# Kernel study: a first chunk worked in token halves, constants on another queue, activations that preload tables, later transposes, and separate x and result slots

### What is the reference?

```python
xn = layernorm(x)                                # 16 x 2048 tokens, D = 1024
# s: attention, 16 heads of 64; keys and values from a strided convolution
q = xn @ q_w.T + q_b
xd = depthwise_conv(xn, conv_w, stride=2, width=3) + conv_b      # 1024 keys
k, v = xd @ k_w.T + k_b, xd @ v_w.T + v_b
s = softmax(q k^T / 8) v @ out_w.T + out_b
# g: every one of 8 experts is computed for every token and scaled by one gate
h = gelu(xn @ w1[e] + b1[e])                     # hidden width 2048
y = sum_e (h @ w2[e] + b2[e])
g = y * norm_g                                   # from softmax of the RMS-normed logits
```

### What was edited?

- Start: layer norm, transposes and layer 1 of chunk 0 are done in two halves of 512 tokens; all eight slices of W1 come first on POOL's queue; the other four tiles are transposed behind the first four groups. The first Gelu waits for `b1` alone, and the per-channel constants are loaded from ACT's queue.
- `preload`: an activation on one element whose result nobody reads, with the function that is used next: Exp behind the Gelus of a chunk, Gelu at a chunk's end.
- Transposes of the next tokens stand behind layer-2 groups 3, 7, 11 and 15 instead of 2, 6, 10 and 14.
- The result goes to two slots of its own (`og`) instead of into x's slot. x's slot is free for the next load when the last addition has read it, and no longer when the result is stored. `mv` and `rstd` hold eight tiles.

The core of the diff (declarations of tiles and semaphores left out):

```diff
                             in_=d_x[T * 128:(T + 1) * 128, :]).then_inc(s_x0[T], 16)
-            e.dma_start(out=b1[:, :, :],
-                        in_=d_b1.rearrange("p (c e) -> p c e", e=NE)).then_inc(s_cst, 16)
-            e.dma_start(out=cw[:, :, :],
-                        in_=d_cw.rearrange("p (c t) -> p c t", t=3)).then_inc(s_cst, 16)
-            for dst, src in [(qb, d_qb), (kb, d_kb), (vb, d_vb), (cb, d_cb)]:
-                e.dma_start(out=dst[:, :], in_=src[:, :]).then_inc(s_cst, 16)
...
             e.dma_start(out=obc.rearrange("p a b -> p (a b)")[:, :],
-                        in_=d_ob[0, :].partition_broadcast(128)).then_inc(s_cst, 16)
+                        in_=d_ob[0, :].partition_broadcast(128)).then_inc(s_obl, 16)
...
             def final(f):
...
                 e.dma_start(out=d_out[r0:r0 + 128, dh * 512:(dh + 1) * 512],
-                            in_=xt[:, f % 4, :]).then_inc(s_st[f % 4], 16)
+                            in_=og[:, f % 2, :]).then_inc(s_st[f % 2], 16)
...
             def xr_load(f):
...
                 if f >= 4:
-                    e.wait_ge(s_st[f % 4], 16 * (f // 4))
+                    e.wait_ge(s_fc, f - 3)
...
                         if T % 8 < 2 and p > 0:
-                            for s in range(4):
-                                e.wait_ge(s_st[s], 16 * 4 * p)
+                            e.wait_ge(s_fc, 16 * p)
...
                             xr_load(f + 4)
-            for s in range(4):
-                e.wait_ge(s_st[s], 16 * 4 * NPASS)
+            for s in range(2):
+                e.wait_ge(s_st[s], 16 * 8 * NPASS)
...
         def _(e):
...
             e.dma_start(out=ident[:, :], in_=d_ident[:, :]).then_inc(s_id, 16)
-            w1_load(0, 0)
-            w1_load(0, 1)
+            for u in range(8):
+                w1_load(0, u)
...
             e.dma_start(out=gw[:, :, :], in_=d_gw.rearrange("p (c e) -> p c e", e=NE)).then_inc(s_gw, 16)
-            for u in range(2, 8):
-                w1_load(0, u)
...
                     if gc + 1 < NGC:
-                        e.wait_ge(s_l1, 16 * gc + 2 * u + 2)
+                        e.wait_ge(s_l1, 16 * gc + 2 * u + 2 if gc else 9 + u)
...
 
-            for T in range(8):
+            for T in range(4):
...
                 for i in range(16):
-                    u, ts = i // 2, i % 2
+                    u, ts = (i // 2, i % 2) if gc else (i % 8, i // 8)
...
                         e.wait_ge(s_w1[u], 16 * (gc + 1))
-                    if gc == 0 and i < 2:
-                        e.wait_ge(s_xe, 4 * (i + 1))
+                    if gc == 0 and i % 8 == 0:
+                        e.wait_ge(s_xe, 4 * (i // 8 + 1))
...
                             mm.then_inc(s_l1, 1)
+                            if gc == 0 and i < 4:
+                                transposes(4 + i)
...
                             values(k0 + i - 1)
-                    if gc in LNB and i % 4 == 2:
-                        if i == 2:
+                    if gc in LNB and i % 4 == 3:
+                        if i == 3:
...
         def _(e):
...
 
-            def ln_rstd(T):
-                s = T % 2
-                e.wait_ge(s_bn, 3 * T + 3)
-                if T >= 2:
-                    e.wait_ge(s_ap, T - 1)
-                e.activation(out=rstd[:, s, 0:1], in_=mv[:, s, 1:2], func=AF.Ln,
-                             bias=eps[:, 0:1]).then_inc(s_rs, 1)
-                e.wait_ge(s_rs, 2 * T + 1)
-                e.activation(out=rstd[:, s, 1:2], in_=rstd[:, s, 0:1], func=AF.Exp,
-                             scale=-0.5).then_inc(s_rs, 1)
+            def ln_rstd(T, w=1):
+                s = T % 8
+                e.wait_ge(s_bn, 3 * (T + w))
+                if T >= 8:
+                    e.wait_ge(s_ap, T - 7)
+                e.activation(out=rstd[:, 0, s:s + w], in_=mv[:, s:s + w, 1], func=AF.Ln,
+                             bias=eps[:, 0:1]).then_inc(s_rs, w)
+                e.wait_ge(s_rs, 2 * T + w)
+                e.activation(out=rstd[:, 1, s:s + w], in_=rstd[:, 0, s:s + w], func=AF.Exp,
+                             scale=-0.5).then_inc(s_rs, w)
+
+            def preload(func):
+                e.activation(out=pre[:, 0:1], in_=eps[:, 0:1], func=func)
...
             def xn_evict(T):
...
 
+            e.dma_start(out=b1[:, :, :],
+                        in_=d_b1.rearrange("p (c e) -> p c e", e=NE)).then_inc(s_b1, 16)
+            e.dma_start(out=cw[:, :, :],
+                        in_=d_cw.rearrange("p (c t) -> p c t", t=3)).then_inc(s_cst, 16)
+            for dst, src in [(qb, d_qb), (kb, d_kb), (vb, d_vb), (cb, d_cb)]:
+                e.dma_start(out=dst[:, :], in_=src[:, :]).then_inc(s_cst, 16)
+            preload(AF.Exp)
...
             ln_rstd(1)
-            for T in range(8):
+            for T in range(4):
                 xn_evict(T)
-                if T + 2 < 8:
+                if T + 2 < 4:
                     ln_rstd(T + 2)
-            e.wait_ge(s_cst, 16 * 9)
+            ln_rstd(4, 4)
+            preload(AF.Gelu)
+            e.wait_ge(s_b1, 16)
...
                 for i in range(16):
-                    u, ts = i // 2, i % 2
+                    u, ts = (i // 2, i % 2) if gc else (i % 8, i // 8)
...
                                  bias=b1[:, uh * 8 + u, e_i:e_i + 1]).then_inc(s_h, 1)
+                    if gc == 0 and i < 4:
+                        xn_evict(4 + i)
                     if kv_l1 and i < 8:
+                        if i == 0:
+                            e.wait_ge(s_cst, 16 * 7)
                         k_evict(0, i)
+                if nj or gc in LNB:
+                    preload(AF.Exp)
...
                                      scale=ng[:, t:t + 1]).then_inc(s_sil, 1)
+                if (nj or gc in LNB or c == 15) and gc + 1 < NGC:
+                    preload(AF.Gelu)
...
         def _(e):
...
                 if T >= 2:
-                    e.wait_ge(s_rs, 2 * (T - 1))
-                    e.wait_ge(s_ap, T - 1)
+                    e.wait_ge(s_bn, 3 * (T - 1))
+                if T >= 8:
+                    e.wait_ge(s_rs, 2 * (T - 7))
+                    e.wait_ge(s_ap, T - 7)
...
                 e.wait_ge(s_bn, 3 * T + 2)
-                e.bn_aggr(out=mv[:, s, :], in_=bns[:, s, :]).then_inc(s_bn, 1)
+                e.bn_aggr(out=mv[:, T % 8, :], in_=bns[:, s, :]).then_inc(s_bn, 1)
...
             def ln_apply(T):
...
                 src = yflat[:, T * 1024:(T + 1) * 1024] if T < 8 else xtw[s]
-                e.wait_ge(s_rs, 2 * T + 2)
+                e.wait_ge(s_rs, 2 * T + 2 if T < 4 or T >= 8 else 16)
...
                     e.wait_ge(s_tr, T - 1)
-                e.tensor_scalar(out=xntm[:, s, :], in0=src, scalar1=mv[:, s, 0:1],
-                                scalar2=rstd[:, s, 1:2], op0=ALU.subtract,
+                e.tensor_scalar(out=xntm[:, s, :], in0=src, scalar1=mv[:, T % 8, 0:1],
+                                scalar2=rstd[:, 1, T % 8:T % 8 + 1], op0=ALU.subtract,
...
             ln_stats(0)
-            for T in range(8):
-                if T + 1 < 8:
+            for T in range(4):
+                if T + 1 < 4:
...
                 ln_apply(T)
-            e.wait_ge(s_cst, 16 * 9)
+            for T in range(4, 8):
+                ln_stats(T)
+            for T in range(4, 8):
+                ln_apply(T)
+            e.wait_ge(s_cst, 16 * 7)
...
                     e.wait_ge(s_obp, dh + 1)
+                    e.wait_ge(s_obl, 16)
...
                     e.wait_ge(s_obv, dh + 1)
-                if f > 0:
-                    e.wait_ge(s_fc, f)
-                e.tensor_tensor(out=tmp[:, :], in0=M[(dh * 8 + t) % 4], in1=obc[:, dh, :],
+                o = og[:, f % 2, :]
+                if f > 1:
+                    e.wait_ge(s_fc, f - 1)
+                    e.wait_ge(s_st[f % 2], 16 * (f // 2))
+                e.tensor_tensor(out=o, in0=M[(dh * 8 + t) % 4], in1=obc[:, dh, :],
...
                 e.wait_ge(s_sil, f + 1)
-                e.tensor_tensor(out=tmp[:, :], in0=tmp[:, :], in1=y[:, dh, t, :],
+                e.tensor_tensor(out=o, in0=o, in1=y[:, dh, t, :],
...
                 e.wait_ge(s_xr[f % 4], 16 * (f // 4 + 1))
-                e.tensor_tensor(out=xt[:, f % 4, :], in0=tmp[:, :], in1=xt[:, f % 4, :],
+                e.tensor_tensor(out=o, in0=o, in1=xt[:, f % 4, :],
...
             def job_out(n):
```

More of the change, by code:

```diff
@@ L104, in build_program @@
         xntm = sb("xntm", [128, 2, 1024], BF16)
-        tmp = sb("tmp", [128, 512], F32)
+        og = sb("og", [128, 2, 512], F32)
         ident = sb("idents", [128, 128], BF16)
@@ L118, in build_program @@
         bns = sb("bns", [128, 2, 12], F32)
-        mv = sb("mv", [128, 2, 2], F32)
-        rstd = sb("rstd", [128, 2, 2], F32)
+        mv = sb("mv", [128, 8, 2], F32)
+        rstd = sb("rstd", [128, 2, 8], F32)
+        pre = sb("pre", [128, 2], F32)
         gl = sb("gl", [128, 8, NE], F32)
@@ L152, in build_program @@
         s_cst = sem("s_cst")
```

(5 more changed lines are left out.)

### What did one profiled run look like?

How to read it: one execution, slowest core, us unless ns; L and a number is a source line. 1 busy time by engine, 2 the same in 40 slices (tenths; PEclk the granted TensorE clock), 3 DMA queues, 4 the chain that set the end, 5 groups by cost and what they waited for, 6 DMA issues and landing times.

```text
span 4631.9 us, 59233 instructions; the slowest of 8 cores (4618.2 to 4631.9 us)
## 1 busy us (share of the span) xinstructions
PE 4433.6 (96%) x21522; PEld 1851.0 (40%) x21522; DVE 1041.7 (22%) x1624; ACT 1611.1 (35%) x2053; POOL 447.4 (10%) x851
## 2 busy tenths in 40 slices
PE   6999999999999999999989999999998999999998
PEld 2444333444443343444434433344443443444443
DVE  3241111111422112111333311111113112111214
ACT  2324443333333433333322244433332333333332
POOL 1101010011010010110011100010010110111000
PEclk9999999999999999999999999999999999999999
DMA  7535343445544443444484444343345433444343
GB/s 146 94 67 80 48 69 58 64 67 77 127 87 73 67 69 60 65 73 64 85 150 85 76 63 65 56 68 63 59 78 127 67 66 61 64 72 69 60 69 91
DMA packets 146467, 352.67 MB, mean 76 GB/s; under 512 B 17416, under 2 KB 17544, under 8 KB 144656
## 3 DMA queue, kind: packets, MB, share of 16 engines
q0 software_dynamic: 121856, 297.92, 41.3%
q1 hardware_dynamic: 24336, 50.97, 3.4%
HBM read 629.90 MB, written 16.78 MB: 140 GB/s over the span
## 4 chain that ended last, share of the span: by engine, by line
PE 85%; ACT 4%; DMA 4%; issue 3%; DVE 2%; SPq 1%; ACTq 0%; DVEq 0%; POOLq 0%
PE pA L438 35%; PE pB L527 34%; PE pV L507 4%; PE pV L511 2%; DMA out<-xt 2%; PE pA L479 2%; PE pS L493 2%; ACT L611 2%; PE pA L493 1%; ACT X L630 1%; ACT h L611 1%; DMA ows<-ow 1%; PE pS L408 1%; DMA obc<-ob 1%; PE pS L378 1%
## 5 line engine op out<-in xcount | busy, mean ns | idle before, releaser
L527 PE MATMUL pB<-W,h 128*128 128x512 bf16 x8192 | 1893.9, 381 | 11.4 <-DVE y L817 11.4
L438 PE MATMUL pA<-xn,W 128*128 128x512 bf16 x8192 | 1806.4, 379 | 49.0 <-ACT h L611 49.0
L821 DVE TENSOR_TENSOR y<-pB,y 128x512 f32<-128x512 f32 x960 | 662.7, 690 | 3075.9 <-PE pB L527 3075.9
L527 PEld LDWEIGHTS pB<-W,h 128*128 128x128 bf16 x8192 | 757.6, 98 | 1075.2 <-issue 247.8
L438 PEld LDWEIGHTS pA<-xn,W 128*128 128x128 bf16 x8192 | 778.9, 98 | 1005.4 <-issue 86.5
L611 ACT ACTIVATE h<-pA,b1s 128x512 bf16<-128x512 f32 x1024 | 697.3, 687 | 1174.4 <-PE pA L438 1173.7
L262 POOL DMA_DIRECT2D W<-w x512 | 270.3, 529 | 1625.7 <-PE pA L438 1612.6
L630 ACT ACTIVATE X<-pA 128x1024 bf16<-128x1024 f32 x256 | 261.5, 1022 | 323.5 <-PE pV L512 323.5
L268 POOL DMA_DIRECT2D W<-w x256 | 135.3, 535 | 2328.8 <-PE pB L527 2307.1
L630 ACT ACTIVATE X<-pS 128x1024 bf16<-128x1024 f32 x256 | 262.2, 1024 | 274.9 <-PE pV L512 274.3
L611 ACT ACT_TABLE_LOAD x60 | 77.0, 1283 | 454.0 <-PE pA L438 435.0
(11 more groups left out here) (113 smaller groups left out, 1520.3 us busy)
## 6 DMA issues: line engine op xcount, KB each, us to landing
W<-w POOLq DMA_DIRECT2D x512, 256.0 KB, 4.2
W<-w POOLq DMA_DIRECT2D x256, 512.0 KB, 7.5
xt<-x SPq DMA_DIRECT2D x64, 256.0 KB, 3.5
out<-xt SPq DMA_DIRECT2D x64, 256.0 KB, 3.7
xt<-x SPq DMA_DIRECT2D x24, 512.0 KB, 4.7
qws<-qw POOLq DMA_DIRECT2D x32, 256.0 KB, 5.6
ows<-ow POOLq DMA_DIRECT2D x7, 1024.0 KB, 12.5
y<-x SPq DMA_DIRECT2D x8, 512.0 KB, 13.4
```

The costliest lines, as they stand in the source:

```text
L438: mm = e.matmul(A[i % 2], W1[:, u, cc, :], xn[half][:, cc, ts * 512:(ts + 1) * 512], start=(cc == 0), stop=(cc == 7))
L527: mm = e.matmul(B[i % 2], h[:, u, t * 128:(t + 1) * 128], W2[:, dh, u, :], start=(u == 0), stop=(u == 7))
L821: e.tensor_tensor(out=y[:, dh, t, :], in0=B[i % 2], in1=y[:, dh, t, :], op=ALU.add).then_inc(s_y, 1)
```

### How fast was the old version?

| what | us |
|---|---|
| median of 3 runs (4635.55 to 4651.48) | 4642.79 |
| the profiled execution's own time | 4633.42 |
| its span on the slowest core, 5 (all cores: 4618.2 to 4631.9) | 4631.9 |
| PE busy | 4433.6 (96%) |
| ACT busy | 1611.1 (35%) |
| DVE busy | 1041.7 (22%) |
| start of layer 1 of the first chunk | 31.14 |
| start of layer 2 of the first chunk | 80.52 |

### What did the forecast say?

The prediction took TensorE, busy for 96% of the span, to bound the kernel. Savings of 20 (start), 26 and 24 (tables), 23 (transposes) and 9 us (slots) sum to 102 off 4642.8, about 4541 us, range 4515 to 4585.

### What happened to the run time?

Change in run time: -3.0%.

The changed kernel took 4508.93 us (median of 4 runs, 4487.16 to 4750.39), the kernel before 4647.14 us (median of 4 runs, 4635.55 to 5268.13); the ratio is 0.9695, 95% interval 0.9605 to 0.9785. In the profiled executions the slowest core's span fell from 4631.9 to 4485.6 us, by 146.3 us.

The account below looks back on a forecast made before the run.

Parts of the forecast that it names:

- Tables: Layers 1 and 2 of the chunks: preloads take a 1.28 us table load out of Gelu's and Exp's chains; 26 and 24 us.
- Transposes: Later token tiles: one more group of about 1.7 us ahead covers most of TensorE's 19.5 and 10.9 us waits; 23 us.
- Start: First chunk: starting near 22.5 us without 17.5 us wait gives 26 us, later transposes take back some 6; 20 us.
- Separate result slots: Pass boundaries and tail: waits on final additions and the store-load-add lockstep ease, VectorE still pacing the tail; 9 us.
- The forecast's other side: 64 chunks: preloaded table lacks the logarithm, extra 1.28 us loads precede q's eviction and layer norms; some 4665 us, chance 0.03.

### Why was the prediction right in direction and too small?

The main cause of the gain is that ScalarE's table loads were taken out of the chains that TensorE waits for. Without the two preloads of a chunk the changed kernel took 78.9 us more (span 4564.5 against 4485.6 us), and the kernel before with these preloads alone took 78.8 us less (4553.1 against 4631.9 us): over half of the 146.3 us. That the two agree so closely is chance, as the same core's span moved by 68.6 to 80.9 us in the first comparison and 74.2 to 103.3 in the second; layer 1 (31.9 to 35.0 us) and layer 2 of the chunks with attention jobs (38.2 to 39.1 us) moved alike on every core. The forecast had this cause, but 102 us for the whole change, 4541 us as the likeliest time and 4515 as the lowest; 4508.9 us were measured in the median, and a span of 4485.6 in the profiled execution. Every step named a real wait; the sizes were off.

- **Tables, forecast 50 us, measured 72.** This is the step that failed most, with 22 of the 44 us that the forecast lacked: the waits of TensorE for Gelu and for the first exponentials (31.5 and 28.3 us) were taken as all that a table load costs, and then cut. They were a lower bound. A wait is counted from the end of the last product, but the next product could have started 0.16 us before that end, as products start every 0.216 us and take 0.379; and behind a late exponential the score was 0.63 us late and the first values a further 0.15, in the mean of 50 chunks. So a chunk lost up to 0.70 us at Gelu and 0.77 at the exponential, where the rows say 0.54 and 0.56. The forecast cut both sums because ScalarE ends too late in the 14 chunks with two attention jobs. That was right for Gelu (about 0.33 instead of 0.70 us came back behind those chunks) and wrong for the exponential, where all 50 chunks gained.
- **Transposes, forecast 23 us, measured 40.9.** The forecast let one more group of layer 2 ahead of the later tokens' transposes cover most of 30.4 us of waits. That was too little: none was left. Besides, each of the 24 waits cost its 0.16 us, and behind the wait of 2.2 to 2.5 us that opened each of the six chunks the granted clock fell to half for a stretch in four of them, 1.7 us each time. The terms were not independent either. The long wait was long because a table load of 1.28 us stood in it, so the preloads alone, in the kernel before, took 14.3 us of these 40.9. With the preloads in place, moving the transposes back cost 25.9 us in these chunks. Without the preloads, and with all else of the change, the chunks took 180.8 us, 36.5 less than before (217.3).
- **Start, forecast 20 us, measured 16.6.** The wait of 17.5 us for the last constant was read rightly. The forecast also counted some 8 us for an earlier first product, less 6 for the later transposes. The earlier start was worth nothing: TensorE waited 6.42 us for the fifth tile after its first group, and its first groups took 3.6 us each instead of 1.7. With the wait for the constants shortened and nothing halved, the second chunk of the same core began at 91.19 us, against 92.35 with the whole change and 108.95 before (one execution).
- **Separate result slots, forecast 9 us, measured 16.9, by the timelines alone.** The forecast gave no working for its 9 us. VectorE's additions at the boundary to the third pass no longer wait 7.75 us for x, and TensorE no longer 8.86 us for VectorE (10.3 us of layer 2 there). At this place TensorE's longest wait was 2.9 to 24.8 us over all cores of the two kernels without the slots (the kernel before, and the same with the preloads), and at most 1.6 in the three with them (the changed kernel, whole or without the preloads or the later transposes). All of VectorE's waits for x at the final additions (36.0 us in 16 places) are gone; in their place it waits 23.7 us in 17 places, at most 3.2, for a result slot to be stored. From the start of TensorE's last product to the end it is 12.2 instead of 18.0 us; with the slots and another part undone it was 12.5 and 11.8. The other boundaries went both ways: waits for the projection's weights rose from 5.2 to 10.2 us. The 16.9 us compare the slowest cores, core 5 before and core 1 after; core against the same core it was 9.1 to 23.1. No run has the slots alone, so their share is argued, not shown.
- **The forecast's other side did not come.** It feared that a preloaded table would serve the exponential and not the logarithm, so that further loads of 1.28 us cost more than the gain, some 4665 us. For that time, 124 us above 4541, 97 such loads would have to stand in TensorE's way, a number that the forecast doesn't work out. The changed kernel has 121 loads, as many as before: 117 in `preload` and 4 at Silu, none at a logarithm.

That last point is what the Trainium skill states in "ScalarE: Activation LUTs", section "Table sets: the hidden batching unit": a logarithm and then an exponential need one load, as one set holds both. The trace agrees for the set that a preload of Exp brings in here: none of the 121 loads stands at a logarithm.

### What carries over to other kernels?

When the limiting engine is 96% busy, many waits of half a microsecond at the same place are worth more than the long one that catches the eye: about 110 of them cost 72 us, the start 17. Read such a wait from the starts of the instructions around it rather than from the idle time, and ask what instruction (here a table load of 1.28 us) could be issued while its engine has nothing to do. Check also whether two of the planned savings shorten the same chain before adding them up. Where executions differ at a few places, as at the pass boundaries here, compare stretch by stretch and core by core rather than by the span.

### What did the runs show of the hardware?

- In a stream of products the idle time in a row is shorter than the time lost. A 128x512 product takes 0.379 us and the next starts after 0.216, so 0.16 us are lost before the idle time begins to count. The Trainium skill, in "TensorE: Matmul & The Clock Gate", sections "Single matmul latency" and "Back-to-back issue gap", gives formulas that come to 379 and 216 ns at 512 columns, as its figures for the single product and for the gap of isolated products. This trace has 379 ns, and 0.216 us in a stream with weight loads.
- In the kernel before, a wait of TensorE of 2.17 to 2.53 us was followed by a stretch at half the granted clock (1.2 of 2.4 GHz) in four of six chunks (2.53, 2.53, 2.52 and 2.18 us; not behind 2.18 and 2.17); behind waits of 0.9 to 1.25 us in these chunks the timelines read here show none. Such a stretch cost 1.7 us beyond the wait itself.
- A table load took 1.283 us in the mean of every group, for Gelu, Exp, the logarithm and Silu alike, and could follow the instruction before it at once (in the changed kernel one starts at 1052.11 us, where a Gelu of 0.69 us had started at 1051.41).
